# Attention in a vision tower: TensorE scores two units and then sums two, in place of one and one

### What does this kernel compute?

```python
h = tok(x)                                   # (8, 3138, 128)
qkv = layernorm(h) @ Wqkv.T + bqkv           # 8 heads of 16, q and k rotated
attn = softmax(einsum('bhqd,bhkd->bhqk', q, k) * 16 ** -0.5)
h = h + einsum('bhqk,bhkd->bhqd', attn, v) @ Wproj.T + bproj
h = h + gate * (layernorm(h) @ We[idx] + be[idx])
```

### What was edited?

Units are counted through an image, n = 0 to 599. Before, TensorE's order was scores of n+2, sum of n, scores of n+3, sum of n+1. After, it is scores of n+2, scores of n+3, the background halves that belong to them, sum of n, sum of n+1. No wait and no buffer of another engine is changed.

```diff
-                    qk(b, h, 0, 2)
-                    pv(b, h, 0, 0)
-                    for kt in range(1, NT):
-                        qk(b, h, kt, 0)
-                        pv(b, h, kt - 1, 1)
-                        qk(b, h, kt, 1)
-                        background(kt, 0)
-                        pv(b, h, kt - 1, 2)
-                        third_bank_free(kt)
-                        qk(b, h, kt, 2)
-                        background(kt, 1)
-                        pv(b, h, kt, 0)
-                    for u in range(2):
...
-                        pv(b, h, NT - 1, u + 1)
+                def place(n):
+                    return n // UPH, n % UPH // NU, n % NU
+
+                for first in range(0, UPI, 2):
+                    for n in (first + 2, first + 3):
+                        if n >= UPI:
                             with pe.If(b < B - 1):
+                                first_scores(following(b), 0, n - UPI)
+                            continue
+                        h, kt, u = place(n)
+                        if u == 2 and kt > 0:
+                            third_bank_free(h, kt)
+                        if kt == 0 and u < 2:
+                            first_scores(b, h, u)
                         else:
+                            qk(b, h, kt, u)
+                    for n in (first + 2, first + 3):
+                        h, kt, u = place(n)
+                        if n < UPI and kt > 0 and u > 0:
+                            background(h, kt, u - 1)
+                    for n in (first, first + 1):
+                        h, kt, u = place(n)
+                        pv(b, h, kt, u)
```

More of the change, by code:

```diff
@@ L922, in _, with background @@
             with pe.Fori(0, B) as b:
-                for h in range(HEADS):
+                def background(h, kt, half):
                     a_at, c_at = A_AT.get(h, {}), C_AT.get(h, {})
-                    def background(kt, half):
-                        bank = S[(h + kt + 1) % 2][:, 2, :]
-                        if kt in a_at:
-                            with pe.If(b < B - 1):
[L931 to L946, removed]
-                    qk(b, h, 0, 2)
-                    pv(b, h, 0, 0)
-                    for kt in range(1, NT):
-                        qk(b, h, kt, 0)
-                        pv(b, h, kt - 1, 1)
-                        qk(b, h, kt, 1)
-                        background(kt, 0)
-                        pv(b, h, kt - 1, 2)
-                        third_bank_free(kt)
-                        qk(b, h, kt, 2)
-                        background(kt, 1)
-                        pv(b, h, kt, 0)
-                    for u in range(2):
-                        if h < HEADS - 1:
-                            first_scores(b, h + 1, u)
-                        else:
-                            with pe.If(b < B - 1):
-                                first_scores(following(b), 0, u)
-                        pv(b, h, NT - 1, u + 1)
@@ new lines, in background @@
+                    bank = S[(h + kt + 1) % 2][:, 2, :]
+                    if kt in a_at:
+                        with pe.If(b < B - 1):
+                            before_piece(following(b), a_at[kt], bank, half)
+                    if kt in c_at:
+                        with pe.If(b > 0):
+                            after_piece(b, c_at[kt], bank, half)
+                    if (h, kt) == MAXIMA_AT and half == 1:
+                        with pe.If(b + (1 - needed) * B < B - 1):
+                            maxima(following(b))
@@ new lines, in third_bank_free @@
+                def third_bank_free(h, kt):
+                    a_at, c_at = A_AT.get(h, {}), C_AT.get(h, {})
+                    if kt - 1 in a_at:
+                        with pe.If(b < B - 1):
+                            pe.wait_ge(a_drained, NA * following(b) + a_at[kt - 1] + 1)
+                    if kt - 1 in c_at:
+                        with pe.If(b > 0):
+                            pe.wait_ge(c_drained, NCP * b + c_at[kt - 1] + 1)
+                def place(n):
+                    return n // UPH, n % UPH // NU, n % NU
```

### What did one profiled run look like?

The page is one execution under the profiler, slowest core; times in us unless marked ns, Lnnn a source line. Parts: engine busy times, 40 slices in busy tenths (PEclk is TensorE's granted clock), DMA queues, the critical chain, the costliest instruction groups (busy, mean ns, idle before and its releaser), DMA issues.

```text
span 6003.9 us, 146957 instructions
## 1 busy us (share of the span) xinstructions
PE 5805.1 (97%) x52100; PEld 1851.5 (31%) x52100; DVE 1418.7 (24%) x3211; ACT 5008.6 (83%) x4826; POOL 341.3 (6%) x1608
## 2 busy tenths in 40 slices
PE   3999999999999999999999999999999999999995
PEld 2233223333333333333333333333333333322332
DVE  7104001252112421134110341104311142000224
ACT  0788988888888888888888888888888888899882
POOL 0000000000000000000000000000000000000000
PEclk7999999999999999999999999999999999999997
DMA  2211211131111211121121220212211130210201
GB/s 97 40 37 30 46 26 24 37 90 20 35 37 40 74 30 35 26 64 50 30 48 24 74 46 16 46 37 62 46 37 24 37 90 14 37 26 17 54 17 57
DMA packets 109283, 251.93 MB, mean 42 GB/s; under 512 B 18253, under 2 KB 78104, under 8 KB 104984
## 3 DMA queue, kind: packets, MB, share of 16 engines
q1 hardware_dynamic: 108720, 243.58, 18.1%
HBM read 139.34 MB, written 104.17 MB: 41 GB/s over the span
## 4 chain that ended last, share of the span: by engine, by line
PE 96%; DVE 2%; DMA 0%; issue 0%; SPq 0%; ACT 0%; DVEq 0%; ACTq 0%
PE PO L889 46%; PE S L874 44%; PE S L805 1%; PE S L793 1%; PE S L798 1%; PE S L843 1%; PE S L822 1%; PE S L796 0%; PE S L829 0%; DVE DX L655 0%; DVE XN L550 0%; DVE QB L606 0%; ACT E L476 0%; DVE QSH L613 0%; DVE RF L619 0%
## 5 line engine op out<-in xcount | busy, mean ns | idle before, releaser
L476 ACT ACTIVATE E<-S 128x1024 f32<-128x1024 f32 (+1 forms) x4800 | 5001.7, 1042 | 884.0 <-PE S L874 543.7
L889 PE MATMUL PO<-E,VST 128*32 128x256 f32 (+1 forms) x38400 | 3121.5, 397 | 0.2 <-ACT E L476 0.2
L874 PE MATMUL S<-QA,KA 98*128 98x512 bf16 (+1 forms) x11200 | 2975.2, 359 | 49.3 <-DMA QA<-shift_scratch 33.8
L874 PEld LDWEIGHTS S<-QA,KA 98*128 98x128 bf16 x11200 | 710.9, 98 | 2171.4 <-issue 2038.6
L889 PEld LDWEIGHTS PO<-E,VST 128*32 128x32 f32 x38400 | 756.6, 108 | 1708.2 <-issue 1155.8
L444 POOL COPY VST<-VH 128x16 f32 (+1 forms) x1600 | 338.1, 211 | 5555.1 <-PE PO L889 5398.8
L714 DVE COPY OB<-PO 128x512 f32<-128x512 f32 x64 | 44.2, 691 | 1194.2 <-PE PO L889 1194.2
L606 DVE TENSOR_SCALAR QB<-S,BQK 128x448 f32<-128x448 f32 (+1 forms) x112 | 76.6, 684 | 561.3 <-PE S L805 560.9
L805 PE MATMUL S<-XNT,WQK 128*128 128x224 f32 x448 | 129.7, 379 | 40.3 <-DVE QB L606 39.7
L655 DVE RECIPROCAL DX<-DX 128x3138 f32<-128x3138 f32 x8 | 158.1, 19766 | 18.4 <-DMA DX<-o_scratch 14.7
L567 DVE COPY H<-S 128x512 f32<-128x512 f32 (+1 forms) x56 | 35.5, 633 | 520.0 <-PE S L793 519.5
(11 more groups left out here) (82 smaller groups left out, 1275.9 us busy)
## 6 DMA issues: line engine op xcount, KB each, us to landing
qk_scratch<-PARTS SPq DMA_DIRECT2D x48, 784.5 KB, 5.4
QA<-qk_scratch SPq DMA_DIRECT2D x384, 98.1 KB
KA<-qk_scratch SPq DMA_DIRECT2D x384, 98.1 KB
o_scratch<-OB SPq DMA_DIRECT2D x64, 392.5 KB, 3.1
h_scratch<-H SPq DMA_DIRECT2D x8, 1600.0 KB, 5.9
v_scratch<-VRES SPq DMA_DIRECT2D x8, 1600.0 KB, 5.4
VH<-v_scratch SPq DMA_DIRECT2D x64, 200.0 KB, 5.5
H<-h_scratch SPq DMA_DIRECT2D x8, 1600.0 KB, 8.3
```

The costliest lines, as they stand in the source:

```text
L476: nc.scalar.activation(E[u][0:rows, 0:n * w].rearrange("p (n w) -> p n w", w=w), S[(par + ktp + u) % 2][0:rows, 0:n, 0:w], ACT.Exp, scale= ...
L874: last = nc.tensor.matmul(S[(par + kt + u) % 2][0:r, j, 0:w], KA[par][:, kt * P:kt * P + r], QA[par][:, q0 + j * w:q0 + (j + 1) * w], star ...
L889: last = nc.tensor.matmul(PO[bank][32 * j:32 * j + 32, at:at + pw], VST[(par + kt) % 2][0:r, :], E[u][0:r, j * pw:(j + 1) * pw], start=kt ...
```

### How fast was the old version?

| | before |
|---|---|
| time, median of 3 runs | 6007.87 us (6005.78 to 6008.09) |
| span of the profiled execution | 6003.9 us |
| TensorE busy (PE) | 5805.1 us, 97% |
| ScalarE busy (ACT) | 5008.6 us, 83% |
| VectorE busy (DVE) | 1418.7 us, 24% |
| ScalarE idle before its exponentials | 884.0 us, most of it until scores (L874) were ready |
| chain of work that ended last | PE 96%: sums (L889) 46%, scores (L874) 44% |

### What was expected?

The prediction took TensorE to set the pace before and a closed chain through three buffers E after: 2400 pairs at 0.07 us more make 168 us, so 6176 us. It predicted 6170 us, range 6090 to 6260.

### Did it help?

Change in run time: +6.5%.

The kernel after takes 6394.35 us (median of 4 runs, 6391.45 to 6395.34) against 6006.82 us before: 1.0645 times as long, 95% interval 1.063 to 1.066, 387 us more. The forecast was 6170 us. The work is the same; its waits aren't.

A forecast was written before the change was run, and what follows sets the result against it.

The forecast's parts named there:

- The chain as the new limit: In each pair exponential n+1, scoring n+3, sum n, exponential n+3 close through three buffers E; TensorE idles about 0.3 us.
- The saved turns: On TensorE, a pair's second sum costs 0.43 us, not 0.64; its own work for a pair falls to about 2.0 us.
- The length of the chain: Links of the pair's closed chain: 0.05, 0.53, 0.64, 0.05 and 1.04 us; about 2.33 us against 2.26 before.
- The background: Background pieces between scorings and sums lie inside the chain and should cost what they cost now; no size given.
- The rival: Sum ends early enough that E's wait closes no chain; ScalarE paces, 2.19 us a pair, 5840 us; faster given 0.10.

### Why the kernel became slower, and by more than was forecast

The main cause: putting the scores of units n+2 and n+3 ahead of the sum of unit n closes a chain through the three buffers E. The exponential of n+3 may not write until the sum of n has read; the sum of n now stands behind the scoring of n+3; that scoring waits for the exponential of n+1. A pair so takes 2.42 us, where two units took 2.26 us before; 2400 pairs make 384 of the 387 us lost. With the order kept and three more buffers (so that the exponential waits for the sum of four units earlier) the kernel took 5692 us in place of 6394 us; before the change it took 6007 us.

**The chain as the new limit: right.** The forecast named these links, as a chain that closes once in each pair, and said that TensorE would stand still in each. After the change ScalarE waits 1335 us for sums, in 2389 places, and a pair takes 2.42 us, not 2.26. Two runs without any pairs confirm it from outside: one scoring and one sum in turn but three units ahead took 6390 us, and the old order with the exponential's wait for a sum tightened by one unit took 6272 us. Six buffers in the old order changed nothing (6007 us), so the wait was slack before.

**The saved turns: right in kind.** The forecast said that summing two units in a row saves turns between scoring and summing, and put TensorE's own work for a pair at about 2.0 us. With the chain open, scoring and summing one and one took 6007 us and in pairs 5692 us, so the pairs are worth 314 us, or 0.13 us a pair, which the change threw away on waits. The 2.0 us themselves weren't reached: with the chain open a pair took 2.10 to 2.16 us. The Trainium skill, "TensorEngine Tiling (Array Packing)", Key Properties, says that changing the tiling mode drains TensorE. The traces are in line with that, though they don't show the drain itself: a lone sum, which uses column groups, is followed by a scoring after 0.57 us (2010.11 to 2010.68 before), two sums after 1.00 us (2307.43 to 2308.43 after the change), so the second sum adds 0.43 us. The row of that scoring before the change:

```profile
2010.68 0.60 PE L874 MATMUL S<-QA,KA 98*128 98x512 bf16 x2
```

**The length of the chain: wrong, and this is the step that failed.** The forecast took 2.33 us a pair, 0.07 us more than before; it measures 2.42 us, 0.16 us more. The mis-sized term is the one from a sum's start to the exponential that it releases. The forecast took 0.64 us for the sum, its duration in the trace, and 0.05 us of handover by estimate, 0.69 us together; measured are 0.76 us. Over 2400 pairs the 0.07 us are 168 us of the 218 us between 6176, the forecast's sum, and 6394; most of the rest lies in two links that were each 0.01 us longer than forecast (scoring to sum 0.54, exponential to scoring 0.06).

Both parts of the term were short. By the chain that ended last the sum ends 0.68 us after its start (2305.05 to 2305.73), 0.04 us later than its duration says, and the handover takes 0.08 us, not 0.05. The handover is long because the wait for the sum stands on a semaphore instruction of its own ahead of the exponential. With ScalarE's two waits swapped in the program, the exponential waits for the sum itself, the handover takes 0.02 us, the whole term is 0.71 us, and the kernel took 6253 us: inside the forecast's range of 6090 to 6260 us. The range allowed for no such instruction. It stands in the trace of the kernel before as well, 4800 times (L475 ACTq EVENT_SEMAPHORE), but no exponential waits for a sum there, so its cost didn't show; the price was borrowed from a handover the other way round, and from a duration.

The Trainium skill, "Perfetto Trace Analysis", Summary: the profiler window per engine type, says that a TensorE instruction's end in the profile is an estimate and that semaphore travel isn't in it. The trace agrees: the sum's modelled 0.64 us ends 0.12 us before the exponential that waits for it starts, and 0.07 us where the exponential's own instruction waits for the sum.

**The background: right.** The pieces of other work that run between scorings and sums were forecast to cost what they cost before. From the first to the last exponential the loop took 5741 us before, of which 1600 key tiles of 3.39 us leave 317 us for the background; after, it took 6130 us, and 2400 pairs of 2.42 us leave 322 us. These two remainders hang on pace figures of two decimals; 0.01 us a pair is 24 us. Moving the background behind the sums gained only 50 us, and a scoring then waited for VectorE to drain the third bank in 161 places, 108 us in all; keeping those pieces ahead of the sums gained 74 us more.

**The rival: not what happened, and not what the open chain does either.** The forecast's strongest rival said that the sum might end early enough for the wait for E not to close the chain; ScalarE would then set the pace at 2.19 us a pair, 5840 us. In the kernel after, the wait closes the chain in 2389 places. With the chain opened by more buffers a pair took 2.10 to 2.16 us and the kernel 5692 us, but ScalarE alone didn't set the pace: it was idle for 795 us waiting for scores, in 1617 places, and the chain that ended last was 79% TensorE and 12% ScalarE. Whether TensorE's own work or a longer chain through the two sets of score banks sets that pace isn't settled. Moving the background between the two scorings gained 73 us more, which the longer chain would do.

### What carries over to other kernels?

Before work is reordered, count for each ring of buffers how many units lie between its writer and the reader that frees it, in the order in which each engine issues. Here running the scores one unit further ahead of the sums needed a wait on E that is one unit looser, as one more buffer would allow (the runs used six in place of three). Then price the closed chain link by link, each link from start to start; a duration in the trace plus a guess for the handover was 0.07 us short here, and that was paid 2400 times. Look, too, which of an instruction's waits stands on the instruction itself. A reordering that loses may be right with more buffers: here 1.0645 became 0.9476, and 0.9358 with the background moved as well.

### What did the runs show of the hardware?

Which of two waits stands on the exponential's own instruction was worth 142 us. With the late one on a semaphore instruction ahead of it, the handover took 0.08 us, and 0.76 us passed from the sum's start to the exponential that it frees; with the late one on the exponential itself it was 0.02 us and 0.71 us. The order of the two waits in the program decided it, and in both kernels they came out in the reverse order.

Exponentials that find their scores ready overlap: two that take 1.02 us each took 1.94 us. The Trainium skill, "ScalarE: Activation LUTs", What ACT_TABLE_LOAD costs, gives 93 ns for the overlap of back-to-back activations, and the 0.10 us of this trace agree. The forecast's rival, with 1.04 + 0.05 us a unit, had it the other way round.

The background of a key tile couldn't be moved freely to fill a wait here: the bank that it uses is asked for again, and in 161 places a wait for VectorE, 0.66 us in the one shown, took the place of the wait that it was to fill.
